# A two-layer attention kernel: the order of small operations inside its steady steps is changed

## The diff under test

TensorE: in the short steps the turn of the next rows (`turnA`) moves from slot 5 to the end of slot 6.

```diff
                         if on(i + 1):
                             project_v(i + 1)
-                        if on(i + 2):
-                            turnA(i + 2)
+                    if sl == 6 and on(i + 2):
+                        turnA(i + 2)
                     if sl == 7 and on(i - 2):
```

```diff
                                            in1=gs[:, 0, :], op0=ALU.subtract, op1=ALU.mult).then_inc(n.scaledB, 1)
 
-            def norm_highA(j):
-
-                wait(dve, n.affineA, j, 2, 2)
-                wait(dve, n.v_made, j - 1, 1, 1)
-                V.tensor_copy(nah[:, :, :], nfA[:, :, :]).then_inc(n.highA, 1)
-
             def norm_lowA(j):
...
                     if sl == 6 and on(i - 2, 0):
                         moments(i - 2, 1, n.msB, True)
+                    if sl == 2 and on(i - 2):
+                        norm_o(i - 2)
                     if on(i):
...
                             add_ffn(i - 4, 0)
                         if on(i + 1):
-                            norm_highA(i + 1)
                             norm_lowA(i + 1)
...
                             add_ffn(i - 4, 1)
                     if sl == 2:
-                        if on(i - 2):
-                            norm_o(i - 2)
                         if on(i - 4, 0):
...
                             low_w1(1)
                     if sl == 3:
-                        if on(i - 2):
-                            attn_low(i - 2)
                         if on(i - 4, 0):
...
                         if on(i - 3, 0):
                             gate_up(i - 3, 0)
+                        if on(i - 2):
+                            attn_low(i - 2)
                     if sl == 4:
...
                         if on(i - 2, 0):
                             sumsB(i - 2)
+                        if on(i - 3, 0):
+                            gate_up(i - 3, 1)
                         if on(i + 1, 0):
                             qk_lower(i + 1, 0)
-                        if on(i - 3, 0):
-                            gate_up(i - 3, 1)
                     if sl == 6:
...
                         elif on(i - 3):
                             add_res(i - 3)
+                        if on(i - 3):
+                            sumsB(i - 3)
                     if sl == 1:
                         if i == SHORT:
                             add_ffn(i - 4, 0)
-                            norm_highA(i + 1)
                             norm_lowA(i + 1)
                             add_ffn(i - 4, 1)
-                        if on(i - 3):
-                            sumsB(i - 3)
                     if sl == 2:
```

```diff
             def long_step(i, woven=None):
                 for sl in range(SLOTS):
-                    if sl == 3 and on(i - 2):
-                        attn_high(i - 2)
-                    if sl == 6 and on(i - 3, 0):
-                        hid_higher(i - 3, 1)
                     if sl == 7 and on(i - 3, 0):
...
                     if on(i - 1):
                         exps(i - 1, sl)
-                        if sl in (2, 4, 6):
-                            take_o(i - 1, sl // 2 - 1)
+                    if sl == 6 and on(i - 3, 0):
+                        hid_higher(i - 3, 1)
+                    if sl in (2, 4, 6) and on(i - 1):
+                        take_o(i - 1, sl // 2 - 1)
                     if sl == 0:
...
                             high_w1(0)
                     if sl == 1:
+                        if on(i + 1):
+                            norm_highA(i + 1)
                         if on(i, 0):
...
                         if on(i + 1, 1):
                             qk1_higher(i + 1, 0)
+                        if on(i - 2):
+                            attn_high(i - 2)
                     if sl == 4:
...
                             hid_higher(i - 3, 0)
                     if sl == 5:
-                        if on(i + 1, 0):
-                            qk_higher(i + 1, 0)
                         if on(i - 3, 0):
                             gelu(i - 3, 2)
                             gelu(i - 3, 3)
+                        if on(i + 1, 0):
+                            qk_higher(i + 1, 0)
                     if sl == 6 and i == B + 1:
...
             def short_step(i):
                 for sl in range(SLOTS):
-                    if sl == 6 and on(i + 2):
-                        affineA(i + 2)
+                    if on(i - 1):
+                        exps(i - 1, sl)
                     if sl == 7 and on(i + 2):
...
                     if sl == 7 and on(i - 3):
                         scale_row(i - 3)
-                    if on(i - 1):
-                        exps(i - 1, sl)
                     if sl == 0:
...
                         elif on(i + 1):
                             qk1_higher(i + 1, 0)
+                    if sl == 1 and i == SHORT:
+                        norm_highA(i + 1)
                     if sl == 2 and on(i - 1):
...
                     if sl == 5 and on(i + 1):
                         qk1_higher(i + 1, 1)
+                        take_v(i + 1)
                     if sl == 6:
-                        if on(i + 1):
-                            take_v(i + 1)
                         if on(i - 1):
                             take_o(i - 1, 2)
+                        if on(i + 2):
+                            affineA(i + 2)
 
```

```diff
 
             def long_step(i):
+                if on(i - 2):
+                    add_row(i - 2)
                 if on(i, 0):
                     rope_sum(i, 1)
-                if on(i - 2):
-                    add_row(i - 2)
                 if on(i - 4, 0):
```

```diff
 
                 r = j % STACKS
-                wait(sp, n.qk_low, j, 4, 2 * t + 2)
                 wait(sp, n.t_made, j - STACKS, SLOTS, HALF * (t + 1))
-                for par in range(2):
-                    for piece, js in enumerate((slice(1, 3), slice(1, 4, 2), slice(0, 3, 2))):
+                if on(j, 0):
+                    wait(sp, n.qk_high, j, 2, t + 1)
+                else:
+                    wait(sp, n.qk_biased, j, 4, 2 * t + 2)
+                for piece, js in enumerate((slice(1, 3), slice(1, 4, 2), slice(0, 3, 2))):
+                    if piece == 1:
+                        wait(sp, n.qk_low, j, 4, 2 * t + 2)
+                    for par in range(2):
                         p0 = 64 * par + HD * piece
...
 
             def long_step(i):
+                if on(i - 2):
+                    load_res(i - 2)
                 if on(i, 0) and i > 0:
...
                 if on(i + 2):
                     load_x(i + 2)
-                if on(i - 2):
-                    load_res(i - 2)
                 if on(i - 5, 0):
```

## The computation

```python
# layer 0; the norm's scale and shift come from a small network on cond_1024
nx = _ada_rmsnorm(x, time_emb, w_norm1, t1_w1, t1_b1, t1_w2, t1_b2)
q = (nx @ wq + bq).reshape(b, s, N_HEADS, HEAD_DIM)      # 16 heads of 16; k and v likewise
q = q * c + _rotate_half(q) * si                          # k likewise
scores = jnp.einsum('bshd,bthd->bhst', q, k) / jnp.sqrt(jnp.float32(HEAD_DIM))
probs = jax.nn.softmax(scores, axis=-1)
attn = jnp.einsum('bhst,bthd->bshd', probs, v).reshape(b, s, D_MODEL)
x = x + attn @ wo + bo
nx = _ada_rmsnorm(x, time_emb, w_norm2, t2_w1, t2_b1, t2_w2, t2_b2)
gate = jax.nn.gelu(nx @ w_gate, approximate=False)        # 1024 hidden channels
x = x + gate * (nx @ w_up) @ w_down
# layer 1; _sln is a layer norm with gamma and beta from cond_1024
h = _sln(hidden, w, ln_g, ln_b, Wg, bg, Wb, bb)
qkv = (h @ Wqkv.T + bqkv).reshape(B, N, num_heads, hd, 3)
energy = jnp.einsum('bhqd,bhkd->bhqk', q, k)
att = jax.nn.softmax(energy, axis=-1) / D ** 0.5
out = jnp.einsum('bhqk,bhkd->bhqd', att, v)
h1 = out + hidden                                         # out has passed Wp and bp
return _sln(h1, w, ln_g, ln_b, Wg, bg, Wb, bb) + h1
```

## The kernel as it stood

| | before |
|---|---|
| median of 3 runs | 1968.12 us |
| the profiled execution | 1964.23 us, span 1962.4 us |
| TensorE busy (matmul) | 1808.0 us, 92% |
| VectorE busy | 1438.2 us, 73% |
| ScalarE busy | 1298.1 us, 66% |
| GpSimd busy | 464.7 us, 24% |
| granted TensorE clock | 0.979 on average, 1.00 from 600 to 1900 us |
| 600 to 1200 us (long steps): TensorE / VectorE / ScalarE busy | 580.6 / 450.6 / 409.4 us of 600 |
| 1400 to 1900 us (short steps): TensorE / VectorE / ScalarE busy | 473.5 / 403.9 / 365.5 us of 500 |

### Its profile

The page is one execution under the profiler, slowest core; times in us unless marked ns, Lnnn a source line. Parts: engine busy times, 40 slices in busy tenths (PEclk is TensorE's granted clock), DMA queues, the critical chain, the costliest instruction groups (busy, mean ns, idle before and its releaser), DMA issues.

```text
span 1962.4 us, 45119 instructions
## 1 busy us (share of the span) xinstructions
PE 1808.0 (92%) x17232; PEld 1470.1 (75%) x17232; DVE 1438.2 (73%) x2485; ACT 1298.1 (66%) x2090; POOL 464.7 (24%) x393
## 2 busy tenths in 40 slices
PE   5569999999999999999999999999999999999995
PEld 5447888888888888888888888887666666666663
DVE  4556777777777777777777777666787878787884
ACT  2246676667667667666766766766777777777774
POOL 2322222222222222222222222000222222222223
PEclk9579999999999999999999999999999999999998
DMA  5443544444434444444443444344777777777762
GB/s 176 89 75 75 92 82 88 87 80 89 90 76 82 91 90 81 89 87 81 93 85 75 87 93 82 66 93 75 140 140 128 143 127 145 126 146 125 146 120 67
DMA packets 177158, 196.32 MB, mean 100 GB/s; under 512 B 21489, under 2 KB 146961, under 8 KB 176306
## 3 DMA queue, kind: packets, MB, share of 16 engines
q1 hardware_dynamic: 176946, 193.44, 52.0%
HBM read 49.60 MB, written 25.23 MB: 38 GB/s over the span
## 4 chain that ended last, share of the span: by engine, by line
PE 36%; ACT 19%; issue 15%; DVE 13%; DMA 8%; SPq 6%; POOL 3%; ACTq 0%; POOLq 0%; DVEq 0%
PE d_banks L259 7%; PE d_banks L261 6%; PE d_banks L260 6%; ACT probs L1011 5%; PE o_bank L329 5%; PE s_pair L304 5%; PE d_banks L265 5%; DVE mx L648 5%; DMA qk_sw<-qk 5%; SPq L1380 4%; ACT L1011 3%; PE t_pair L318 3%; DMA stack<-qk_hl 3%; POOL qk L1292 2%; DVE nah L720 2%
## 5 line engine op out<-in xcount | busy, mean ns | idle before, releaser
L648 DVE TENSOR_REDUCE mx<-s_pair 128x4 f32<-128x1024 f32 x512 | 626.2, 1223 | 297.9 <-PE s_pair L304 294.0
L1011 ACT ACTIVATE probs<-t_pair 128x1024 f32<-128x1024 f32 x512 | 526.5, 1028 | 317.5 <-PE t_pair L318 315.4
L259 PE MATMUL d_banks<-nbh,wh 128*128 128x256 f32 x1024 | 300.2, 293 | 22.1 <-DVE xn L743 8.2
L304 PE MATMUL s_pair<-stack 48*128 48x256 f32 x2048 | 262.4, 335 | 62.2 <-DMA stack<-qk_hl 31.5
L260 PE MATMUL d_banks<-nbh,wl 128*128 128x256 f32 x1024 | 287.9, 281 | 0.0
L261 PE MATMUL d_banks<-nbl,wh 128*128 128x256 f32 x1024 | 287.2, 280 | 0.0
L304 PEld LDWEIGHTS s_pair<-stack 48*128 48x128 f32 x2048 | 155.8, 188 | 165.1 <-DVE mx L648 70.1
L329 PE MATMUL o_bank<-probs,val 128*17 128x256 f32 x4096 | 275.3, 387 | 0.0
L259 PEld LDWEIGHTS d_banks<-nbh,wh 128*128 128x128 f32 x1024 | 192.6, 188 | 60.0 <-issue 55.7
L318 PE MATMUL t_pair<-stack 49*128 49x256 f32 x2048 | 213.4, 286 | 19.0 <-ACT probs L1011 17.9
L1288 POOL TENSOR_TENSOR qk_sw<-qk_sw,rope 128x512 f32<-128x512 f32 x64 | 110.8, 1731 | 484.2 <-DMA qk_sw<-qk 484.2
(11 more groups left out here) (126 smaller groups left out, 3771.1 us busy)
## 6 DMA issues: line engine op xcount, KB each, us to landing
stack<-qk_hl SPq DMA_DIRECT2D x768, 128.0 KB, 4.4
qk_sw<-qk SPq DMA_DIRECT2D x256, 64.0 KB, 2.0
x_in<-in_x SPq DMA_DIRECT2D x32, 256.0 KB, 2.9
x_res<-in_x SPq DMA_DIRECT2D x32, 256.0 KB, 3.1
mid<-x_ffn SPq DMA_DIRECT2D x32, 256.0 KB, 4.9
mid_n<-x_nrm SPq DMA_DIRECT2D x32, 256.0 KB, 3.4
x_in<-mid_n SPq DMA_DIRECT2D x32, 256.0 KB, 5.5
x_res<-mid SPq DMA_DIRECT2D x32, 256.0 KB, 4.5
```

Of the source, the lines that this page charges most:

```text
L259: mm(o, ah, bh, start=start and k == 0, stop=False, skip_group_check=True)
L304: last = mm(s_bank[par][:, q * S:(q + 1) * S], stack[p0:p0 + ROWS, r, sl, 0, q * P:(q + 1) * P], stack[p0:p0 + ROWS, r, sl, 1, :], start=T ...
L648: V.tensor_reduce(mx[:, half, :, s::HALF].rearrange("p q c -> p c q"), s_pair[:, :, :].rearrange("p c (q k) -> p c q k", q=TT), AX_X, ALU. ...
L1011: A(probs[:, g % 2, :, h:h + 2, :].rearrange("p k j q -> p j k q"), t_pair[:, :, :].rearrange("p c (k q) -> p c k q", k=TT), ACT.Exp, scal ...
```

## A guess before measuring

The prediction took TensorE to bound both stretches, with only its waits to win: 1968 us less 16 us in long steps and 10 us in short steps gives 1942 us, range 1915 to 1972 us in 8 cases of 10.

## Measured

Change in run time: -2.7%.

The changed kernel takes 1919.53 us (median of 4 runs, 1916.33 to 1924.25), the kernel before 1971.3 us (4 runs, 1967.3 to 1980.79). The ratio is 0.9733, 95% interval 0.9689 to 0.9776: 51.8 us or 2.7% faster.

What follows compares the result with a forecast made beforehand.

Steps and rivals of the forecast that it cites:

- TensorE bounds both stretches; only its waits can be won: Long and short steps: TensorE, busy 97% and 95%, keeps its work unchanged, so only its waits can shrink.
- the waits make 0.57 us a step, net 0.3 us, 10 us: Short steps: TensorE's waits for `probs` and `atl` cost 14.3 us in 25 steps; 32 steps would gain 10 us.
- a third reason that the prediction gave: Short steps, slot 1: `sumsB` leaves the run of maxima; no separate size given within the net 0.3 us a step.
- the cast leaves the list ahead of the waits: Long steps: the cast `nah`, 1.42 us on VectorE, leaves the list ahead of three waits totalling 0.84 us a step.
- the high pieces are sent early: Long steps: early high pieces attack the wait for stacked queries and keys, part of 0.84 us a step; no separate size.
- `norm_o` overtakes a maximum, `gate_up` overtakes `qk_lower`: Long steps: these reorderings help attack the waits, including `xn` and `gated`, within 0.84 us a step; no separate size.
- I give back 0.35 us a step: Long steps, slots 5 to 7: a new chain delays `hid_higher` and brings `xn` level with TensorE, costing 0.35 us a step.
- the prediction's rival: Long steps: the chain makes `turnB` and projection wait 1.3 us a step, short steps gain nothing: 1984 us; slower, chance 0.14.
- the 0.5 us forecast: Long steps: net gain per step after the give-back, 16 us over 33 steps.

## Review

### Why the prediction was right in direction and half in size

The forecast was 1942 us, 26 us less than before; the changed kernel took 1919.53 us, 51.8 us less than the 1971.3 us beside it. The main cause of the gain is the order on ScalarE in the short steps, where `exps`, on which TensorE waits, now comes first in each slot (`take_v` and `affineA` moved with it; the three were not undone one by one). With the short steps' part of the change alone the kernel took 1949.96 us where the kernel before took 1974.53: about half of the gain. With the new order of ScalarE and the later turn of the next rows on TensorE (`turnA`) undone together the short step went from 18.72 back to 19.74 us and the kernel took 1947.38 us; with `turnA` alone undone the short step took 18.98 us, so ScalarE's order carries some three quarters of the 1.0 us, 17 to 21 us in all by the difference of these two kernels. The other half lies in the long steps, which went from 37.63 to 36.79 us: sending the high stack pieces alone and first is worth 0.50 us of it (with the pieces as before 37.29 us a step and 1937.54 us in all), 15 to 18 us in all. The 0.34 us left go to the new orders on VectorE, ScalarE and GpSimd and the earlier `load_res` together, by elimination; they were not tried one by one.

- **"TensorE bounds both stretches; only its waits can be won"**: right. Its busy time stayed at 1808 us while its share rose from 97% and 95% to 99.3% of the long steps' stretch and 97.8% of the short steps'.
- **Short steps, "the waits make 0.57 us a step, net 0.3 us, 10 us"**: the mechanism was right, but the term was mis-sized, and this is the step that failed: the step fell by 1.0 us, and the short part alone took 24.6 us off. There were two errors. The first was to take the listed wait for the whole loss: the wait for `probs` was listed with 0.41 us, but from the scores to the weighted values TensorE went from 1.33 to 0.68 us, 0.65 us. The turn of the next rows, behind VectorE's `atl`, was listed with 0.16 us; it started 0.67 us after the last group of the projection (1608.48 and 1607.81 us), where such a turn with no wait starts 0.36 us after it (823.89 and 823.53 us): 0.31 us more. Together 0.96 us, nearly all of the gain. The list counts a wait only from the end that is drawn for the matmul ahead: the last one ahead of that turn is drawn for 0.28 us (from 1608.04 us), though where nothing waits the next instruction starts 0.12 us behind such a matmul (823.77 and 823.89 us). The Trainium skill's page "Perfetto Trace Analysis", section "Tensor Engine Instruction (MATMUL, LD_WEIGHTS)", says that the profiler estimates a matmul's end from the instruction's size and a buffer delay; the trace agrees, as these drawn ends lie behind the next start. The second error was to hold back half for VectorE's `norm_lowA`, which now has to come behind `exps`: VectorE did wait there, 13.0 us in 24 steps from 1400 to 1850 us, and TensorE did not. The move of `sumsB` out of slot 1, a third reason that the prediction gave, is worth nothing by itself: with the other two undone the step was as long as before.
- **Long steps, "the cast leaves the list ahead of the waits"**: wrong as a cause. With the cast alone put back on VectorE the kernel took 1918.8 us and the long step 36.75 us, the same as without it. The cast is slow on VectorE (410 ns at the least, 1292 ns in the median of that run), and in one long step of the kernel before it ran from 831.26 to 832.68 us beside a GpSimd sum of 831.10 to 832.40 us. The trace of the kernel before and that of the one with the cast put back show the same throughout: all 59 casts that started while a GpSimd operation ran ended 0.27 to 0.30 us after that operation, and the 15 others took 0.41 to 0.43 us. The Trainium skill's page "SBUF — State Buffer", section "Who interferes with whom", says that a VectorE cast can need the port pair that GpSimd uses and then blocks until it is free; the traces agree. But with the other moves made, this time of VectorE was not what TensorE waited for.
- **Long steps, "the high pieces are sent early"**: right, and worth 0.50 us a step, more than the listed 0.3 us. **"`norm_o` overtakes a maximum, `gate_up` overtakes `qk_lower`"**: the waits for `xn` and `gated` are gone and stay gone with the pieces or the cast put back, which fits; neither move was undone alone. Two more waits, 0.3 us a step for `x_ffn` and `probs`, stood in the list of before and not in the sum, and they went as well.
- **"I give back 0.35 us a step" in slots 5 to 7**: the chain (GELUs, `qk_higher`, table load, `exps`, and only then `hid_higher`) is real, but the list of waits does not show it. Two starts of TensorE came 0.27 and 0.29 us later, 0.14 us behind VectorE's last read of the bank. With `hid_higher` alone put back ahead of `exps` the projection started at once again, the kernel took 1911.98 us and the long step 36.62 us; only 0.17 us a step was won, as the wait for the stack came back (7.6 us from 600 to 1200 us). So the price was 0.56 us by these starts and 0.17 us by the step, and nowhere near the 1.3 us that the prediction's rival asked for. The gross gain was larger than stated, and the net, 0.84 us, was more than the 0.5 us forecast.

Summed: 16 us were forecast for 33 long steps, and the 26 measured ones gave 21.7 us; 10 us for 32 short steps, and 24 of them gave 23.9 us. The four steps at the change of layers took 3.6 us back, which was not foreseen; it comes from `hid_higher` behind `exps`, as with that move undone they took 149.97 us, against 154.07 in the changed kernel and 150.47 before. So the total lies inside the stated range (1915 to 1972 us) though both net terms were too small.

### What to carry to other kernels

Price a stall by the starts of the instructions around it, against the same pair where nothing waits, and not by the listed wait: here 0.57 us of listed waits were 0.96 us of time. In a software pipeline put the operation that frees the bottleneck's next buffer first in each slot, and work for later jobs behind it; moving operations in ScalarE's list, and one in TensorE's, won 1.0 us of 19.7 us a step with the same work. An operation that is slow on a busy engine may not need to leave it: put back beside the other moves, the cast cost nothing here. Ask which reader's end the bottleneck's start follows.

### What the runs showed of the hardware

A bank handed from VectorE to TensorE can hold TensorE up without a wait in the list: the start of the matmul follows the end of the read by 0.14 us (770.90 and 771.04 us), while the turn ahead of it is drawn until 771.02 us. In the changed kernel this gap is 0.14 or 0.15 us in all of 25 long steps, and with `hid_higher` put back ahead of `exps`, where the bank is free in time, 0.34 to 0.36 us. And a float32 cast of 128x512 elements on VectorE took between 410 and 3605 ns in one execution (the kernel with the cast put back), with a median of 1292 ns: the 30 that started while a GpSimd operation ran all ended 0.27 to 0.29 us after that operation, and the 7 others took 0.41 to 0.43 us. On ScalarE the cast took 616 to 639 ns in all 64 steps of the changed kernel.
